# A graph attention layer: piece search by one histogram, table built from a pipelined loop with stores on another queue

## The chip, the cores and the metric

The kernel runs on one core of one Trainium2 chip. Its time is the device time of one execution in microseconds, the median of three runs. PE, DVE, ACT, POOL and SP are the engines TensorE, VectorE, ScalarE, GpSimd and SyncE; SPq, ACTq and POOLq are their instruction queues as issuers of DMAs.

## The reference

One layer of attention over a graph of 12500 nodes and 400000 edges, sorted by target `dst`, with four heads of 32:

```python
h = jnp.maximum(_layernorm(x, axis=-1), 0.0)
h = (h @ W_node.T).reshape(num_nodes, H, HD)
e = (edge_features @ W_edge.T).reshape(num_edges, H, HD)
h_src, h_tgt = h[src], h[tgt]
att = jnp.sum(jnp.concatenate([h_src, h_tgt, e], axis=-1) * a, axis=-1)
att = jnp.where(att > 0, att, 0.2 * att)
m = jnp.maximum(segment_max(att, tgt), 0.0)
ex = jnp.exp(att - m[tgt])
denom = segment_sum(ex, tgt) + (num_edges - deg)[:, None] * jnp.exp(-m)
h_prime = segment_sum((ex / denom[tgt])[:, :, None] * h_src, tgt)
return x + h_prime.reshape(num_nodes, H * HD)
```

The kernel needs a table with a row per node (the projected features and the source half of the attention, 132 numbers; the target half, 4 numbers, is kept apart) and, for each node, the position of its first edge in the sorted list.

## The kernel before

Nodes are padded to 12544 = 128 x 98: partition p holds the 98 nodes from 98p on, in 14 groups of 7. Edges are 128 runs of 3125, a run per partition, and each run is done in 125 chunks of 25.

**The prologue** builds the table and finds the first edges, both in one software-pipelined loop over the 14 groups.
- *Table.* SP loads x, two groups at a time (L306). DVE takes mean and variance (`moments`, L716), ACT the square root (`deviation`, L544), DVE normalizes (`normalize`, L734), PE transposes (`turn`, L475), ACT applies ReLU out of PSUM (`relu`, L550), PE projects (`project`, L482), ACT copies the rows out of PSUM (`take_rows`, L556) and issues the store of the group's rows (L563, on ACT's queue).
- *First edges.* `dst` is cut into 640 pieces of 625 edges. `compare` (L647) compares all first edges of the pieces (the heads) with the nodes of a group, PE sums the comparisons (`sum_pieces`, L466), and `find_piece` (L656) turns the sums into numbers of pieces. POOL fetches, for each node, the whole piece that holds its first edge, with one gather per node column (a probe, L402; 128 pieces, one per partition; 98 probes), into one of two buffers. ACT counts the edges below the node's number with a Sign activation that sums (`count_piece`, L537). A group's piece numbers wait until the probes of the group but one before have landed (L660); the probes wait until that group has been counted (L398).

**Behind the loop** SP writes zeros over `seeds`, an array in DRAM with a row per edge, in five stores of 1250 KB, and shifts the first edges by one partition (L332, a DMA of one number for each of 127 partitions), from which DVE works out the nodes' positions (L771 to L780). POOL waits for the table's stores (L427), gathers the table rows of chunk 0 with 25 gathers of 128 rows, then scatters the target halves into `seeds` (`place_seeds`, 98 scatters), and goes on with the chunks.

**The chunks** (125 of them): POOL gathers the rows of the source nodes, PE makes the edge scores, DVE adds, scans for the running maximum and the running sums, ACT does the exponentials and spreads factors, SP stores the running sums. **The tail** merges runs and gathers the last running sum of each node. Neither is touched by the change.

Order is that of the code: each engine runs its own program in order and semaphores join them. `pairwise` (L234) writes a loop with two buffers, the first and last steps written out and the rest a hardware loop. A `link` is a step of DVE that waits for the step before it.

Of the kernel before, what the change touches and what calls it, by code (L numbers as in the profile page):

```python
# [6 lines left out]
BF16 = mybir.dt.bfloat16  # L7
# [5 lines left out]
P = 128  # L13
# [20 lines left out]
ZERO_PARTS = 5  # L34


def gnn_kernel(nc, x, src, dst_runs, dst, heads, run_edges, feats, w_node, w_node_t, w_edge, a_cols, out):
# [12 lines left out]
    HEADS, HEAD = dst.shape  # L50
    QT = HEADS // P
    NG, NO = KT // GROUP, KT // OUT_GROUP
    assert HEADS == QT * P and RUN == T * CHUNK and T % 2 == 1 and N == KT * P and KT % (2 * GROUP) == 0
# [11 lines left out]
    running_v = running[0:E, :].rearrange("(p c) w -> p (c w)", p=P)  # L65
    x_v = x.rearrange("(p k) d -> p (k d)", p=P)
    out_v = out.rearrange("(p k) d -> p (k d)", p=P)

    with ExitStack() as ctx:
# [3 lines left out]
        def sem(name):  # L73
# [14 lines left out]
        group_i = sb("group_i", [P, GROUP, P], I32)  # L88
        group_id = sb("group_id", [P, GROUP, P])
        heads_i = sb("heads_i", [P, QT], I32)  # L90
        head = sb("head", [P, 2, QT])
        past = sb("past", [P, QT, GROUP, P], BF16)
        ones_b = sb("ones_b", [P, 1], BF16)
        signs = sb("signs", [P, 2, HEAD])
        piece = sb("piece", [P, KT])
        piece_i = sb("piece_i", [P, 2, GROUP], I32)
# [18 lines left out]
        mv = sb("mv", [P, 2, GROUP, 2])  # L115
        var = sb("var", [P, GROUP])
        dev = sb("dev", [P, 2, GROUP])
        rstd = sb("rstd", [P, GROUP])
        ht = sb("ht", [P, GROUP * D])
        tab = sb("tab", [P, 2, GROUP, RW])  # L120
# [35 lines left out]
        probe_rows = [dump[:, :, :, :].rearrange("p b c w -> p (b c w)")[:, 0:GROUP * HEAD].rearrange("p (i e) -> p i e", e=HEAD),  # L156
                      sums[:, :, :, :, :].rearrange("p b h w s -> p (b h w s)")[:, 0:GROUP * HEAD].rearrange("p (i e) -> p i e", e=HEAD)]
        probe_rows = [r.bitcast(I32) for r in probe_rows]
# [33 lines left out]
        def pair(name):  # L192
# [7 lines left out]
        x_first, x_next = pair("x_first"), pair("x_next")  # L200
        shifted, held, halved = sem("shifted"), sem("held"), sem("halved")
        located, pool_past, dve_past = sem("located"), sem("pool_past"), sem("dve_past")
        heads_moved, compared, pieces_summed, piece_ready, probe_in, probed = (
            sem("heads_moved"), sem("compared"), sem("pieces_summed"), sem("piece_ready"), pair("probe_in"), sem("probed"))
        x_stats, x_aggr, x_var, x_dev, x_rstd, x_normed = sem("x_stats"), sem("x_aggr"), sem("x_var"), sem("x_dev"), sem("x_rstd"), sem("x_normed")
        transposed, ht_ready, projected, tab_ready, table_out, tgt_kept = (
            pair("transposed"), sem("ht_ready"), sem("projected"), sem("tab_ready"), pair("table_out"), sem("tgt_kept"))
# [77 lines left out]
        def _(sp):  # L285
            sp.dma_start(heads_i[:, :], heads).then_inc(heads_in, 16)
# [7 lines left out]
            x_pairs = x_v.rearrange("p (a b n) -> p b a n", b=2, n=GROUP * D)  # L294
            x_to = [x_all[b].rearrange("p (a n) -> p a n", n=GROUP * D) for b in range(2)]

# [7 lines left out]
            def load_x(a, arrived):  # L304
                for b in range(2):
                    sp.dma_start(x_to[b][:, bass.ds(a, 1), :], x_pairs[:, b, bass.ds(a, 1), :]).then_inc(arrived[b], 16)  # L306

            load_x(0, x_first)
            load_x(1, x_next)
# [3 lines left out]
            with sp.Fori(0, NG // 2 - 2) as j:  # L313
                for b in range(2):
                    sp.wait_ge(x_next[b], 16 * (j + 1))
                sp.wait_ge(x_stats, 2 * j + 2)
                load_x(j + 2, x_next)


            sp.wait_ge(zeros_set, 1)  # L320
            for b in range(2):
                sp.wait_ge(table_out[b], 16 * NG // 2)
# [3 lines left out]

            for j in range(ZERO_PARTS // 2):
                zero_seeds(j)
# [4 lines left out]
            for j in range(ZERO_PARTS // 2, ZERO_PARTS):  # L333
                zero_seeds(j)
            for b in range(2):
                load_feats(b, b)
# [640 lines left out]
```

## Time and profile before

| | us |
|---|---|
| median of 3 runs | 4372.34 (4371.7 to 4374.97) |
| the profiled execution | 4376.61 |
| its span, first to last instruction | 4374.6 |
| busy POOL | 3266.4 (75% of the span) |
| busy DVE | 2343.9 (54%) |
| busy ACT | 1345.6 (31%) |
| busy PE | 800.0 (18%) |

The profile is of one execution. A group of instructions is shown as: line, engine, operation, output<-input, count, then total busy time and mean ns of one, then the engine's idle time ahead of them and what ended it (`issue` is time in which the engine waited for nothing that the profile shows). In the order of time a row has the start and the duration in us, the engine, the line and the operation, and in brackets the idle time before it with its releaser. A DMA row on SPq or ACTq is the issue, not the transfer. All indirect DMAs of POOL stand at lines L381 and L384, the two helpers. The granted clock is TensorE's, 1.00 for 2.4 GHz and 0.50 for 1.2 GHz.

### The profile page before, as it was taken

What the parts mean: (1) busy time and instruction counts of PE and PEld (TensorE: products, weight loads), DVE (VectorE), ACT (ScalarE), POOL (GpSimd) and SP (SyncE); (2) the same over time, 40 slices, a digit from 0 to 9 for tenths busy, and PEclk for the clock granted to TensorE, in tenths of its full rate; (3) what the DMA queues carried; (4) which work ended last, traced back from release to release, by engine and by line L of the source; (5) the groups of instructions that cost most, each with busy time, mean ns of one, the idle gap of its engine ahead of it and who ended that gap; (6) DMA issues with size and microseconds to landing.
All of it is one profiled execution on the core that took longest, in us unless ns stands there. A gap on an engine that the chain in (4) does not pass through costs nothing.

```text
span 4374.6 us, 20909 instructions
## 1 busy us (share of the span) xinstructions
PE 800.0 (18%) x4044; PEld 779.0 (18%) x4044; DVE 2343.9 (54%) x2990; ACT 1345.6 (31%) x969; POOL 3266.4 (75%) x3434
## 2 busy tenths in 40 slices
PE   4301212121212121212121212121212121212110
PEld 4201212121212121212121212121212121212110
DVE  7205555555555555555555555555555555555553
ACT  5402333333333333333333333333333333333330
POOL 6677777777777777777777777777777777777757
PEclk7555555555555555555555555555555555555555
DMA  8703444444444444444444444444444444444444
GB/s 260 242 2 109 152 127 152 127 152 128 151 128 151 128 152 127 152 127 152 127 152 127 152 127 152 128 152 127 152 128 151 128 151 128 151 128 150 128 140 141
DMA packets 225886, 616.65 MB, mean 141 GB/s; under 512 B 117056, under 2 KB 129856, under 8 KB 209232
## 3 DMA queue, kind: packets, MB, share of 16 engines
q1 hardware_dynamic: 98864, 359.93, 22.6%
q0 software_dynamic: 114240, 249.95, 21.3%
q10 hardware_dynamic: 12768, 6.62, 0.7%
q14 instruction: 10, 0.08, 0.0%
q8 instruction: 4, 0.07, 0.0%
HBM read 378.66 MB, written 237.57 MB: 141 GB/s over the span
## 4 chain that ended last, share of the span: by engine, by line
POOL 66%; issue 25%; DMA 4%; ACT 2%; DVE 2%; POOLq 0%; PE 0%; SPq 0%; ACTq 0%; DVEq 0%
POOL rows L381 62%; POOL dump L381 2%; POOL seeds L384 2%; DMA src_c<-in_src 1%; ACT dump L614 1%; DMA dump<-in_dst,piece_i 1%; DMA rows<-table,src_c 1%; ACT signs L541 1%; DMA dump<-running,last_idx 0%; DVE banks L864 0%; DVE past L651 0%; DVE sums L793 0%; DMA table<-tab 0%; POOLq L250 0%; PE banks L486 0%
## 5 line engine op out<-in xcount | busy, mean ns | idle before, releaser
L381 POOL DMA_INDIRECT rows<-table,src_c x3125 | 2955.4, 946 | 960.5 <-issue 946.2
L520 PE MATMUL banks<-wscore,feat_c 128*128 128x8 f32 x3250 | 714.4, 362 | 3314.6 <-DVE banks L864 3281.9
L520 PEld LDWEIGHTS banks<-wscore,feat_c 128*128 128x128 f32 x3250 | 702.7, 332 | 3326.4 <-DVE banks L864 3128.2
L793 DVE TENSOR_TENSOR_SCAN sums<-fade_w,banks 128x3432 f32<-128x3432 f32 (+1 forms) x126 | 913.4, 7249 | 4.3
L838 DVE TENSOR_TENSOR att<-att,rows 128x100 f32<-128x100 f32 (+1 forms) x126 | 43.5, 345 | 1595.9 <-DMA rows<-table,src_c 1595.9
L598 ACT ACTIVATE expd<-expo 128x100 f32<-128x100 f32 (+1 forms) x126 | 36.0, 286 | 2600.4 <-DVE expo L853 2600.4
L614 ACT ACTIVATE dump<-sums 128x3300 f32<-128x3300 f32 (+1 forms) x126 | 773.9, 6142 | 0.3 <-DVE sums L793 0.3
L864 DVE TENSOR_TENSOR banks<-rows,banks 128x3300 f32<-128x3300 f32 (+1 forms) x126 | 765.0, 6071 | 0.0
L606 ACT ACTIVATE fade_w<-fade 128x3432 f32<-128x3432 f32 (+1 forms) x126 | 383.4, 3043 | 83.4 <-DVE fade L860 83.4
L381 POOL DMA_INDIRECT dump<-running,last_idx x98 | 99.5, 1015 | 31.7 <-issue 28.4
L384 POOL DMA_INDIRECT seeds<-seed_val,seed_idx x98 | 94.9, 969 | 29.9 <-issue 29.9
L821 DVE COPY seed_s<-tgt_s 128x4 f32<-128x4 f32 x126 | 21.0, 166 | 139.4 <-DMA seed_c<-seeds 139.4
L381 POOL DMA_INDIRECT dump<-in_dst,piece_i x49 | 58.9, 1202 | 38.5 <-ACT signs L541 18.0
L381 POOL DMA_INDIRECT sums<-in_dst,piece_i x49 | 49.8, 1016 | 14.9 <-issue 14.9
L863 DVE COPY banks<-sums 128x132 f32<-128x132 f32 x126 | 51.9, 412 | 12.9
L858 DVE SCALAR_TENSOR_TENSOR expd<-expo,expd 128x100 f32<-128x100 f32 (+1 forms) x126 | 33.1, 262 | 39.6 <-ACT banks L599 39.6
L793 DVE TENSOR_TENSOR_SCAN top<-keep,att_s 128x104 f32<-128x104 f32 (+1 forms) x126 | 47.0, 373 | 10.0
L486 PE MATMUL banks<-wc,ht 128*128 128x136 f32 x196 | 45.3, 416 | 27.3 <-ACT ht L554 27.2
L793 DVE TENSOR_TENSOR_SCAN tgt_s<-keep,seed_s 128x104 f32<-128x104 f32 (+1 forms) x126 | 47.0, 373 | 4.3
L615 ACT ACTIVATE dump<-top 128x100 f32<-128x100 f32 (+1 forms) x126 | 48.9, 388 | 0.0
L541 ACT ACTIVATE signs<-dump,half_id 128x625 f32<-128x625 int32 x49 | 39.3, 804 | 30.9 <-DMA dump<-in_dst,piece_i 30.6
L907 DVE COPY fin_top<-dump 128x28 f32<-128x28 f32 x14 | 2.5, 182 | 81.9 <-DMA dump<-running,last_idx 81.9
(131 smaller groups left out, 766.9 us busy)
## 6 DMA issues: line engine op xcount, KB each, us to landing
running<-dump SPq DMA_DIRECT2D x124, 1700.0 KB, 6.5
feat_c<-in_feats SPq DMA_DIRECT2D x125, 832.0 KB, 8.1
rows<-table,src_c POOLq DMA_INDIRECT x3125, 2.5
rows<-in_x SPq DMA_DIRECT2D x21, 448.0 KB, 4.0
table<-tab ACTq DMA_DIRECT2D x14, 462.0 KB, 7.3
out<-fade_w SPq DMA_DIRECT2D x14, 448.0 KB, 4.6
seeds<-blank SPq DMA_DIRECT2D x5, 1250.0 KB, 8.0
seed_c<-seeds SPq DMA_DIRECT2D x125, 50.0 KB, 6.9
```

Source lines behind the costliest of these rows:

```text
L381: return pool.indirect_dma_start(to, None, rows_of, bass.IndirectOffsetOnAxis(ap=idx, axis=0))
L384: return pool.indirect_dma_start(rows_of, bass.IndirectOffsetOnAxis(ap=idx, axis=0), values, None)
L486: last = pe.matmul(banks[:, 4 + i // 3, (i % 3) * RW:(i % 3 + 1) * RW], ht[:, i * P:(i + 1) * P], wc[:, :], start=True, stop=True)
L520: last = pe.matmul(banks[:, 7, SCORES + i * 2 * H:SCORES + (i + 1) * 2 * H], feat_c[:, b, i, :], wscore[:, :, :].rearrange("p a h -> p (a ...
L541: act.activation(signs[:, (b + i) % 2, :], probe_rows[b][:, i, :], ACT.Sign, bias=half_id[:, bass.ds(s * GROUP + i, 1)], scale=-1.0, accum ...
L606: act.activation(narrow4(fade_w[:, b, :, :, :], slots), narrow(fade[:, b, :, :], slots)[:, :, None, :].to_broadcast([P, H, HW, slots]), AC ...
L614: act.activation(dump[:, b, 0:hi - lo, 0:W].rearrange("p c (h w) -> p h w c", h=H), narrow4(sums[:, b, :, :, :], slots)[:, :, :, 1:slots], ...
L615: act.activation(dump[:, b, 0:hi - lo, W:RW].rearrange("p c h -> p h c"), narrow(top[:, b, :, :], slots)[:, :, 1:slots], ACT.Copy).then_in ...
L793: return dve.tensor_tensor_scan(dst_ap, factors, plus, 0.0, ALU.mult, combine)
L838: dve.tensor_tensor(att_t, att_t, rows_h[:, :, HD, :], ALU.add).then_inc(scored, 1)
L863: dve.tensor_copy(terms_t[:, :, :, 0], sums_old[:, :, :, old])
L864: dve.tensor_tensor(terms_t[:, :, :, 1:slots], rows_h, share_t[:, :, None, :].to_broadcast([P, H, HW, n]), ALU.mult).then_inc(terms_ready, 1)
```

## The change

- **Heads histogram.** The piece search is done once for all nodes. Pieces have 250 edges (1600 of them), and SP loads their first edges straight out of `dst`, 1600 single numbers on 80 partitions. A head is split into partition and column of its node (rounding by a large constant); DVE marks in two bf16 arrays which partition it belongs to and before which columns it lies, PE sums 20 products of the two, a small matmul adds the partitions before, and one step writes all 98 columns of piece numbers.
- **Probes** go out in one straight row, into six buffers instead of two. Counting is done three groups behind (`LATER`).
- **Table.** Moments and deviations run four groups ahead (`AHEAD`). DVE, not ACT, copies the rows out of PSUM, into four buffers instead of two, and SP issues the stores. `ht` has two buffers. PE turns group g before it projects g-1. The whole of x is loaded at once by 14 loads.
- **Order.** The boundaries of the runs (`find_boundaries`) come behind the table on DVE. On SP the zeros follow the table and the target table, all five together, with the first loads of features behind them and the shift after that.

```diff
+PROBES = 6
+PIECE = 250
+PIECE_PARTS = 80
+LATER = 3
+AHEAD = 4
+TABS = 4
...
@@ SP @@
-            sp.dma_start(heads_i[:, :], heads).then_inc(heads_in, 16)
+            sp.dma_start(heads_i[:, :], first_of_pieces).then_inc(heads_in, 16)
...
-            load_x(0, x_first)
-            load_x(1, x_next)
+            for g in range(NG):
+                sp.dma_start(x_all[g % 2][...], x_v[:, g * GROUP * D:(g + 1) * GROUP * D]).then_inc(x_in[g], 16)
...
+            for g in range(NG):
+                sp.wait_ge(tab_ready, g + 1)
+                sp.dma_start(table_v[:, g * GROUP:(g + 1) * GROUP, :], tab[:, g % TABS, :, 0:W]).then_inc(table_out[g % TABS], 16)
+            sp.wait_ge(tgt_kept, NG)
+            sp.dma_start(tgt_table_v, tgt_all[:, :, :].rearrange("p k h -> p (k h)")).then_inc(tgt_out, 16)
...
+            for j in range(ZERO_PARTS):
                 zero_seeds(j)
             for b in range(2):
                 load_feats(b, b)
+            sp.wait_ge(located, 1)
+            sp.dma_start(fe[0:P - 1, KT:KT + 1], fe[1:P, 0:1]).then_inc(shifted, 16)
...
@@ POOL @@
+            pool.wait_ge(piece_ready, 1)
+            for s in range(NG):
+                at_least(pool, probed, GROUP * (s - PROBES + 1))
                 for i in range(GROUP):
-                    gather(probe_rows[b][:, i, :], dst, piece_i[:, b, i:i + 1]).then_inc(probe_in[b], 16)
+                    gather(probe_rows[s % PROBES][:, i, :], pieces, piece_i[:, s * GROUP + i:s * GROUP + i + 1]).then_inc(probe_in[s % PROBES], 16)
...
@@ PE @@
+            for q in range(QT):
+                last = pe.matmul(banks[:, 7, 0:KT + 1], in_part[:, q, :], before_column[:, q, :], start=(q == 0), stop=(q == QT - 1))
+            last.then_inc(counted, 1)
+            pe.wait_ge(later_ready, 1)
+            pe.wait_ge(parts_taken, 1)
+            pe.matmul(banks[:, 6, 0:1], later[:, :], in_parts[:, :], start=True, stop=True).then_inc(earlier_counted, 1)
...
+            turn(0, 0, 0)
+            for g in range(1, NG):
+                turn(g, g % 2, g // 2)
+                project(g - 1)
             project(NG - 1)
...
@@ ACT @@
+            for g in range(AHEAD):
+                deviation(g)
+            act.wait_ge(halved, 1)
+            for g in range(NG):
+                relu(g)
+                if g + AHEAD < NG:
+                    deviation(g + AHEAD)
+                if g >= LATER:
+                    count_piece(g - LATER)
+            for s in range(NG - LATER, NG):
+                count_piece(s)
...
@@ DVE @@
+            def find_pieces():
...
+                link(head_step, dve.tensor_scalar(head_part[:, :], heads_i[:, :], 1.0 / KT, 0.5 / KT - 0.5, ALU.mult, ALU.add))
+                link(head_step, dve.tensor_scalar(head_whole[:, :], head_part[:, :], ROUND, None, ALU.add))
+                link(head_step, dve.tensor_scalar(head_first[:, :], head_whole[:, :], -ROUND, float(KT), ALU.add, ALU.mult))
+                link(head_step, dve.tensor_tensor(head_column[:, :], heads_i[:, :], head_first[:, :], ALU.subtract))
+                dve.tensor_tensor(in_part[:, :, :], first_id[0:QP, None, :].to_broadcast([QP, QT, P]),
+                                  head_first[:, :, None].to_broadcast([QP, QT, P]), ALU.is_equal).then_inc(parts_marked, 1)
+                dve.tensor_tensor(before_column[:, :, :], column_id[:, None, :].to_broadcast([QP, QT, KT + 1]),
+                                  head_column[:, :, None].to_broadcast([QP, QT, KT + 1]), ALU.is_gt).then_inc(columns_marked, 1)
...
+                dve.tensor_scalar(piece_i[:, :], banks[:, 7, 0:KT], earlier[:, 0:1], 0.0, ALU.add, ALU.max).then_inc(piece_ready, 1)
...
+            def take_rows(g):
+                i = g % TABS
+                dve.wait_ge(projected, g + 1)
+                at_least(dve, table_out[i], 16 * (g // TABS))
+                dve.tensor_copy(tab[:, i, 0:GROUP - 1, :].rearrange("p (a i) w -> p a (i w)", i=3), banks[:, 4:6, 0:3 * RW])
+                dve.tensor_copy(tab[:, i, GROUP - 1, :], banks[:, 6, 0:RW]).then_inc(tab_ready, 1)
...
+            find_pieces()
+            spread_weights()
+            for g in range(AHEAD):
+                moments(g)
+            place_weights()
+            for g in range(NG):
+                normalize(g)
+                if g + AHEAD < NG:
+                    moments(g + AHEAD)
+                if g:
+                    take_rows(g - 1)
+            take_rows(NG - 1)
+            find_boundaries()
```

What one round of the loop is on DVE before, at the group whose moments are taken as the third (`past` are the comparisons with the heads, `st` and `mv` the moments, `xn` the normalized x):

```order
L651 TENSOR_SCALAR past<-group_id,head 128x896 [waits pieces_summed,heads_moved]
L651 TENSOR_SCALAR past<-group_id,head 128x896 x4
L654 TENSOR_SCALAR head<-head 128x5
L723 BN_STATS st<-rows 128x6 [waits x_normed,x_next0]
L723 BN_STATS st<-rows 128x6 x6
L728 BN_AGGR mv<-st 128x2 [waits x_stats]
L728 BN_AGGR mv<-st 128x2 x6
L732 TENSOR_SCALAR var<-mv 128x7 [waits x_aggr,x_dev]
L659 TENSOR_SCALAR piece<-banks 128x7 [waits pieces_summed]
L661 TENSOR_SCALAR piece_i<-banks 128x7 [waits probe_in0]
L737 RECIPROCAL rstd<-dev 128x7 [waits x_normed,x_dev]
L741 TENSOR_SCALAR xn<-fade_w,mv,rstd 128x128 [waits x_rstd]
```

And the same group's round now (`tab` is a buffer of table rows, `tgt_all` the target halves):

```order
L711 RECIPROCAL rstd<-dev 128x7 [waits x_dev]
L715 TENSOR_SCALAR xn<-fade_w,mv,rstd 128x128 [waits x_rstd]
L715 TENSOR_SCALAR xn<-fade_w,mv,rstd 128x128 x6
L700 BN_STATS st<-fade_w 128x6 [waits x_aggr,x_in5]
L700 BN_STATS st<-fade_w 128x6 x6
L704 BN_AGGR mv<-st 128x2 [waits x_stats]
L704 BN_AGGR mv<-st 128x2 x6
L707 TENSOR_SCALAR var<-mv 128x7 [waits x_aggr]
L723 COPY tab<-banks 128x816 [waits projected]
L724 COPY tab<-banks 128x136
L726 COPY tgt_all<-tab 128x28 [waits tab_ready]
```

The comparisons and the piece numbers with their wait for `probe_in` have left the round, and the copies out of PSUM, which wait for `projected`, have come into it, behind the moments of a group four ahead.

SP before, from the end of the loads of x to the feature loads (`seeds<-blank` are the zeros, `fe<-fe` the shift):

```order
L313 REGISTER_ALU
L313 COMPARE_AND_BRANCH
L325 DMA seeds<-blank 128x2500 [waits table_out1,table_out0,zeros_set]
L325 DMA seeds<-blank 128x2500
L330 DMA tgt_table<-tgt_all 128x392 [waits tgt_kept]
L332 DMA fe<-fe 127x1 [waits located]
L325 DMA seeds<-blank 128x2500 x3
L302 DMA feat_c<-in_feats 128x1664 x2
```

SP now, from the last loads of edge numbers to the store of the first edges:

```order
L316 DMA src_c<-in_src 128x25
L317 DMA dst_c<-in_dst_runs 128x26
L330 DMA table<-tab 128x7x132 [waits tab_ready] x14
L332 DMA tgt_table<-tgt_all 128x392 [waits tgt_kept]
L335 DMA seeds<-blank 128x2500 [waits zeros_set]
L335 DMA seeds<-blank 128x2500 x4
L320 DMA feat_c<-in_feats 128x1664 x2
L343 DMA fe<-fe 127x1 [waits located]
L345 DMA first_edge<-fe_i 128x98 [waits nodes_placed]
```

The stores of the table have come onto SP, and the shift has moved from between the zeros to behind all five and both feature loads.

## Rows read from the trace of the kernel before

**Rows 1.** Groups by line, whole span; the columns are explained below the table above.
```profile
L381 POOL DMA_INDIRECT rows<-table,src_c x3125 | 2955.4, 946 | 960.5 <-issue 946.2
...
L384 POOL DMA_INDIRECT seeds<-seed_val,seed_idx x98 | 94.9, 969 | 29.9 <-issue 29.9
```

**Rows 2.** Order of time, 145 to 215 us: start, duration, what, idle time before.
```profile
167.90 0.38 ACTq L563 DMA_DIRECT2D table<-tab  x1
...
174.54 0.83 SPq L325 DMA_DIRECT2D seeds<-blank  x2
...
175.29 0.94 POOL L381 DMA_INDIRECT rows<-table,src_c  x1 [8.50 <-DMA table<-tab]
...
180.33 0.76 SPq L332 DMA_DIRECT2D fe<-fe  x1
...
184.87 0.26 DVE L772 TENSOR_TENSOR deg<-fe 128x98 f32<-128x98 f32 x1 [4.56 <-DMA fe<-fe]
...
187.09 0.21 ACT L590 ACTIVATE seed_idx<-seed_at 128x7 int32<-128x7 f32 x1 [7.41 <-DVE last_at L780]
...
197.07 0.17 DVE L789 MEMSET sums<- 128x132 f32 x1 [9.73 <-DMA seeds<-blank]
...
207.75 1.00 POOL L384 DMA_INDIRECT seeds<-seed_val,seed_idx  x1 [0.30 <-issue]
```

**Rows 3.** Groups by line and shape, the first 200 us.
```profile
L541 ACT ACTIVATE signs<-dump,half_id 128x625 f32<-128x625 int32 x49 | 39.3, 804 | 30.9 <-DMA dump<-in_dst,piece_i 30.6 <-issue 0.3
...
L559 ACT ACTIVATE tab<-banks 128x816 f32<-128x816 f32 x14 | 11.7, 836 | 8.3 <-PE banks L486 8.3
```

**Rows 4.** Order of time, DVE alone, 56 to 82 us.
```profile
70.55 0.17 DVE L661 TENSOR_SCALAR piece_i<-banks 128x7 int32<-128x7 f32 x1 [4.77 <-DMA dump<-in_dst,piece_i]
...
72.87 3.06 DVE L651 TENSOR_SCALAR past<-group_id,head 128x896 bf16<-128x896 f32 x5
...
79.22 1.89 DVE L741 TENSOR_SCALAR xn<-rows,mv,rstd 128x128 f32 x7
```

**Rows 5.** Order of time, POOL alone, 50 to 145 us.
```profile
72.57 3.50 POOL L381 DMA_INDIRECT sums<-in_dst,piece_i  x1 [0.30 <-issue]
...
79.83 0.95 POOL L381 DMA_INDIRECT dump<-in_dst,piece_i  x1 [0.30 <-issue]
```

**Rows 6.** Order of time, all engines, the first 120 us.
```profile
0.75 0.38 SPq L286 DMA_DIRECT2D heads_i<-in_heads  x1
...
2.39 0.26 DVE L640 CAST head<-heads_i 128x5 f32<-128x5 int32 x1 [2.39 <-DMA heads_i<-in_heads]
...
10.75 1.65 POOL L381 DMA_INDIRECT dump<-in_dst,piece_i  x1 [5.99 <-DVE piece_i L661]
...
17.77 1.44 DVE L723 BATCH_NORM_STATS2 st<-rows 128x6 f32<-128x128 f32 x7
...
20.06 1.44 DVE L723 BATCH_NORM_STATS2 st<-fade_w 128x6 f32<-128x128 f32 x7
...
36.19 1.89 PE L486 MATMUL banks<-wc,ht 128*128 128x136 f32 x14
...
39.97 0.98 PE L479 MATMUL banks<-ident,xn 128*128 128x128 f32 x7 [1.89 <-DVE xn L741]
```

**Rows 7.** Of the page: DMA queues, then DMA issues.
```profile
q10 hardware_dynamic: 12768, 6.62, 0.7%
...
out<-fade_w SPq DMA_DIRECT2D x14, 448.0 KB, 4.6
```

**Rows 8.** One line's instructions, durations in ns as min/median/max.
```profile
L919 DVE TENSOR_TENSOR fade_w<-dump,d x14: 1091/1092/1093, 4247.9 to 4368.8; 128x896 f32<-128x896 f32 x14
```

**Rows 9.** Order of time, PE alone, 56 to 82 us.
```profile
57.99 3.54 PE L486 MATMUL banks<-wc,ht 128*128 128x136 f32 x14 [1.94 <-ACT ht L554]
...
73.08 1.75 PE L479 MATMUL banks<-ident,xn 128*128 128x128 f32 x7 [3.11 <-DVE xn L741]
```

**Rows 10.** PE alone in one stretch: length, busy, granted clock, DMA share, GB/s.
```profile
65.60:157.00 91.40, 48.42 (x413) 0.50 0.86 257
```

More of the change, by code:

```diff
@@ L285, in _ @@
         def _(sp):
-            sp.dma_start(heads_i[:, :], heads).then_inc(heads_in, 16)
+            with nc.allow_non_contiguous_dma("one element of each piece"):
+                sp.dma_start(heads_i[:, :], first_of_pieces).then_inc(heads_in, 16)
             sp.dma_start(wn[:, :], w_node).then_inc(weights_in, 16)
@@ L423, in place_seeds @@
                 gather(tail_end_i[:, :], first_edge, tail_next_i[:, :]).then_inc(tail_end_in, 16)
-            for b in range(2):
-                pool.wait_ge(table_out[b], 16 * NG // 2)
+            for i in range(TABS):
+                pool.wait_ge(table_out[i], 16 * len(range(i, NG, TABS)))
             def gather_chunk(t, b, before):
@@ L465, in _ @@
         def _(pe):
-            def sum_pieces(g, b, before):
-                pe.wait_ge(compared, g + 1)
-                at_least(pe, piece_ready, g)
-                for i in range(GROUP):
-                    for q in range(QT):
-                        last = pe.matmul(banks[:, 7, i:i + 1], past[:, q, i, :], ones_b[:, :], start=(q == 0), stop=(q == QT - 1))
-                last.then_inc(pieces_summed, 1)
             def turn(g, b, before):
                 pe.wait_ge(x_normed, g + 1)
-                at_least(pe, ht_ready, 2 * g)
+                at_least(pe, ht_ready, 2 * (g - 1))
                 for i in range(GROUP):
@@ L507, in turn_and_project @@
-            def turn_and_project(g, b, before):
-                if not (isinstance(g, int) and g == 0):
-                    project(g - 1)
-                turn(g, b, before)
-            pairwise(pe, NG, sum_and_prepare, turn_and_project, more=2)
+            pe.wait_ge(parts_marked, 1)
+            pe.wait_ge(columns_marked, 1)
+            for q in range(QT):
+                last = pe.matmul(banks[:, 7, 0:KT + 1], in_part[:, q, :], before_column[:, q, :], start=(q == 0), stop=(q == QT - 1))
@@ L580, in _, with deviation @@
-            pairwise(act, NG, deviation, relu_and_count, more=2, after=2)
-            for g in range(NG - 2, NG):
-                count_piece(g, g % 2, g // 2)
+                    k = s * GROUP + i
+                    at_least(act, probed, k - 1)
+                    act.activation(signs[:, k % 2, :], probe_rows[s % PROBES][:, i, :], ACT.Sign, bias=half_id[:, k:k + 1], scale=-1.0,
+                                   accum_out=below[:, k:k + 1]).then_inc(probed, 1)
+            def deviation(g):
+                act.wait_ge(x_var, g + 1)
+                act.activation(dev[:, g, :], var[:, g, :], ACT.Sqrt).then_inc(x_dev, 1)
@@ L713, in find_boundaries, with moments @@
                 dve.tensor_scalar(same[:, :], banks[:, 6, 0:P], tail_id[:, 0:1], None, ALU.is_equal).then_inc(same_ready, 1)
-            def moments(g, b, before):
-                if isinstance(g, int) and g < 2:
-                    dve.wait_ge(x_first[b], 16)
-                else:
-                    dve.wait_ge(x_next[b], 16 * before)
-                at_least(dve, x_normed, g - 1)
+            def moments(g):
+                dve.wait_ge(x_in[g], 16)
+                at_least(dve, x_aggr, g)
```

241 lines of the change are left out of this document (89 added, 152 removed).

## The prediction

> **What bounds the kernel now.** I read the groups by line first, then the order of time round the places where POOL waits. Over the span one group is nearly everything [rows 1]: the 3125 gathers of table rows take 2955.4 us, with 960.5 us of gaps before them, of which 946.2 are the fixed gap of POOL's own issue. So a gather costs about 1.25 us, and the 98 scatters into the seeds cost (94.9 + 29.9) / 98 = 1.27 us each. From its first gather of table rows POOL does not stop: 3907.4 us for the 3125 (8.5 us of their gaps lie before the first), 124.8 for the scatters, 2.5 for two single gathers; 175.29 + 4034.7 = 4210.0, and the last 164.6 us of the span are the tail. The change touches neither the chunks nor the tail. What it can move is the moment of the first gather of table rows (call it T, now 175.29 [rows 2]), and gaps between that gather and the scatters.
>
> T is set by the building of the table: the last store is issued at 167.90, has landed at 174.5, and POOL starts 0.8 us behind that; it had been idle for 8.50 us, since 166.8 [rows 2]. The build is slow because three things are coupled in it. Each probe of 128 pieces fetches 320 KB, the counting of one takes ACT 804 ns [rows 3], and there are two buffers: DVE stood 4.77 us in front of the next piece numbers for the landing of the probes before [rows 4], and those numbers stand ahead of the normalizing in DVE's order. The 3.06 us of comparing per group [rows 4] also lie in it; a gather that began just before one took 3.50 us [rows 5]. Fourteen groups from about 22 us to 168 are 10.4 us each.
>
> **Start of the probes.** POOL's first probe is at 10.75 [rows 6]. After the change it needs the one histogram. Its edges are 1600 single numbers from scattered places (100 per DMA engine) instead of 128 short rows, which landed 1.6 us after their issue at 0.75 [rows 6]. No row has such a load. Bounds: no dearer than now, 2.4; or the price of a packet of the table's store, 0.7% x 4374.6 x 16 / 12768 = 38 ns [rows 7], times 100 = 3.8 us more, 6.2. I take 4.5. The shift of 127 single numbers landed within 4.56 us of its turn with other traffic ahead of it [rows 2], which speaks against worse. Four linked steps of 0.2 us: 5.3. The two comparisons have 2560 and 1980 elements; two-tensor operations run at 1092 ns for 896 [rows 8], 1.22 ns each, so 3.1 and 2.4: 10.8. Twenty short bf16 matmuls and five small steps in a row on PE and DVE: about 3.5 (an estimate, small instructions taking 0.17 to 0.26 us in rows 4 and 6): 14.3. POOL starts a probe some 1 us later: 15.3, with ends 12.5 and 18. Then 98 probes at 1.25 and 0.7 more for the first (1.65 instead of 0.95 [rows 6]): POOL is free at 138.5. T can't be before about 138.7. This floor holds if probes never wait: six buffers let them run five groups ahead, and a count of 250 numbers can't cost more than the 804 ns for 625, with room for 7 x 0.8 = 5.6 us in a round.
>
> **Start of the table.** Behind the histogram DVE spreads the weights (0.9 us, six small instructions), takes moments of four groups at 20.06 - 17.77 = 2.29 us each [rows 6], and places the weights (0.5, four): 14.3 + 0.2 + 0.9 + 9.2 + 0.5 = 25.1. The first group has no rows to take: 1.89 + 0.25 to normalize and 2.3 for the next moments, so group 1 is normalized from 29.6. x is loaded by then: 14 loads in a row are 6.4 MB, and four of them are needed.
>
> **One round of the table.** Now a closed chain: normalize g (0.25 + 1.89 [rows 4]), turn g and project g-1 on PE, take the rows of g-1 on DVE, normalize g+1. The moments lie beside PE's work, ReLU and counts on ACT too. The rows are copied by DVE instead of ACT (836 ns for the large piece [rows 3]); at 1.22 ns each its 816 elements are 1.00, the 136 some 0.25, the target part 0.15: 1.4, and two handovers add 0.2. PE's part depends on its clock. At 1.2 GHz: 3.54 + 1.75 [rows 9]; at 2.4 GHz: 1.89 + 0.98 [rows 6]. A round is 2.14 + 0.2 + 1.4 + 5.29 = 9.0 or + 2.87 = 6.6.
> The Trainium skill's page "VectorE: DVE Perf Modes", section "The TRN2 errata", speaks against this move: a copy out of PSUM has a fixed part of 120 cycles of 0.96 GHz and one cycle per fp32 element on DVE. From that page the copies would be 0.98 and 0.27 us (estimate), against 1.00 and 0.25 above: the same sum. That it was 0.84 on ACT, off this chain, the trace shows.
>
> The clock stood at 0.50 from 65.6 to 157 us while PE was busy 48.4 of 91.4 us, 53% [rows 10]; before and after that there were bursts at the full level [rows 6]. In the new round PE is busy 5.3 of 9.0 us, 59%, in one piece, with a pause of 3.7 us. That is a little more favourable than before, not steady work. I take a quarter of the way from the low to the full level: 8.4 us.
>
> **T.** Group 13 is normalized from 29.6 + 12 x 8.4 = 130.4; its round ends 8.4 later; then the last projection (3.1) and its two copies (1.2): 143.1; issued at 143.2. The store goes through SP, whose queue holds nothing else by then. It lands after 4.6 us, as the stores of 448 KB at the end do [rows 7], not 6.6, since probes of 128 KB in place of 320 no longer fill the engines: 147.8. POOL 0.8 later: T = 148.6. At the low level throughout: 29.6 + 13 x 9.0 + 3.5 + 1.2 + 5.5 = 156.8. At the full level: 29.6 + 13 x 6.6 + 1.9 + 1.2 + 5.5 = 124.0, so the floor of 138.7 decides.
> The gain is 175.3 - 148.6 = 26.7 us; its ends are 18.5 and 36.6.
>
> **What is behind T.** Scatters begin 32.5 us behind T (207.75 - 175.29 [rows 2]). They need the zeros and the node positions. Zeros are now the last on SP, but their start follows the table's last store issue, 5.4 us before T, where before it was 0.75 before T. Zeros took from 174.54 to 196.9, 22.4 us [rows 2]: done at T + 17. The shift now stands behind all zeros and two loads of features (1.7 MB, some 4.5 us): landed by T + 22, plus 2.5 us of node steps (184.87 to 187.09 [rows 2]) T + 24.5. Cover left: 8 us. Behind the last ReLU (at about 135) 28 counts are left; at the full 0.8 us, twice what 250 numbers should need, they end at 158, which is T + 9 and ahead of the shift's turn. If these covers were gone, each microsecond behind T + 32.5 would be one of the span. The boundaries moved behind the table (3.3 us of DVE) lie beside this. All at nothing.
>
> **Sum.** The profiled execution has 4376.6 us around its span of 4374.6, 4.3 over the median of 4372.3; the 2.0 us outside the span stay. Its time would be 4349.9; against the median, 4345.6.
>
> **Rivals.**
> 1. The full clock carries the table and the probes decide: POOL has no gap before T, gain 36.6, 4335.7. For: the round has a pause of 3.7 us only. Against: the long stretch at 0.50 with 53% busy [rows 10]. 0.20.
> 2. The low clock throughout, or copies and waits dearer by 0.5 us a round: gain 12 to 19, 4353 to 4360. For: rows 10. Against: bursts did come. 0.20.
> 3. The gain is eaten: DVE's normalizing holds POOL's descriptors as comparing did (3.50 us [rows 5]). If each of the fourteen blocked POOL for its 1.89 us, the probes would end at 165, T = 166, gain 9, 4363; with further slips no change. Against: the probe at 79.83 took 0.95 with normalizing beside it from 79.22 to 81.11 [rows 4, 5]. 0.06.
> The Trainium skill's "GPSIMD Engine Reference", table of section 1, says that SBUF access is shared with VectorE and contended by DVE's two-port modes and by instructions with two SBUF inputs. By that rule normalizing should block as comparing does; this trace shows it for comparing only.
> 4. Slower: the load of single numbers. Everything hangs on it, table and probes. I took 2.1 us over the present landing; at (26.7 + 2.1) / 100 = 0.29 us per number and engine the gain is gone, and at 0.5 the time is 4372.3 + 50 - 28.8 = 4393.5. Against: the 127 numbers of the shift, at most 4.56 us / 127 = 36 ns each [rows 2]. 0.04.
>
> **How the numbers follow.** The forecast (T between 143 and 153) has 0.50, its own range 4340 to 4350. Two in ten left out: the low end is rival 1 with probes 2 us earlier, 4334; the high end is in rival 2, 4358. A measurement of this kernel can tell 0.2%, 8.7 us, from no change. Faster by more than that: the forecast, rivals 1 and 2, and half of rival 3, 0.93; the other half of rival 3 within it, 0.03; rival 4 slower, 0.04.
>
> **What would show it.** First probe near 15 us; first gather of table rows near 149; its releaser the last table store, with POOL idle about 10 us before it. A round (normalize to normalize) of 8 to 9 us, PE in one piece in it. Probes of 0.95 us without one of 3.5. From T to the first scatter 32.5 us, with no wait but issue, and the tail 164.6 us long. I am wrong if POOL waits for probes' buffers, for the shift or for the zeros, if the round is far from 8.4, or if the chunks' pace changes from 1.25 us per gather.

## The result: 0.63% less, from a table whose last store is issued 33 us earlier

The changed kernel takes 4345.18 us (median of 4 runs, 4344.56 to 4349.26), the kernel before beside it 4373.66 (4 runs, 4371.7 to 4375.68): ratio 0.9937, 95% interval 0.992 to 0.9954. In two of the later sets of runs, each on one chip, the same pair differed by 33.1 us (there the changed kernel had a little unused memory, below) and by 36.7 us.

The profiled execution of after took 4349.26 us, with a span of 4347.5. Busy over the span and the costliest groups, from the page:

```profile
PE 781.7 (18%) x3576; PEld 763.9 (18%) x3576; DVE 2324.4 (53%) x2930; ACT 1298.1 (30%) x927; POOL 3257.6 (75%) x3435
...
L388 POOL DMA_INDIRECT rows<-table,src_c x3125 | 2960.7, 947 | 955.9 <-issue 935.1
...
L391 POOL DMA_INDIRECT seeds<-seed_val,seed_idx x98 | 95.2, 971 | 29.9 <-issue 29.9
```

These answer to [rows 1]. The chunks are as they were; their gathers are the 3125 of 947 ns. Now the place where the time went, the order of time from 131 us on, answering to [rows 2]:

```profile
131.29 3.62 SPq L330 DMA_DIRECT2D table<-tab  x2
...
134.23 0.29 DVE L724 COPY tab<-banks 128x136 f32<-128x136 f32 x1
...
135.55 5.75 SPq L335 DMA_DIRECT2D seeds<-blank  x5
...
135.98 0.95 POOL L388 DMA_INDIRECT dump<-in_dst,piece_i  x1 [0.30 <-issue]
...
140.29 0.95 POOL L388 DMA_INDIRECT rows<-table,src_c  x1 [3.36 <-DMA table<-tab]
...
147.29 0.77 SPq L343 DMA_DIRECT2D fe<-fe  x1
...
162.96 0.26 DVE L750 TENSOR_TENSOR deg<-fe 128x98 f32<-128x98 f32 x1 [15.70 <-DMA fe<-fe]
...
165.22 0.21 ACT L572 ACTIVATE seed_idx<-seed_at 128x7 int32<-128x7 f32 x1 [18.56 <-DVE last_at L758]
...
172.81 1.00 POOL L391 DMA_INDIRECT seeds<-seed_val,seed_idx  x1 [0.30 <-issue]
```

The last rows are copied at 134.5, their store has landed at 139.5 and releases POOL, which makes its first gather of table rows at 140.29 (this moment is T, as in the prediction; 175.29 before). Its last probe began at 135.98 and POOL then waited 3.36 us, so the probes are only 3.4 us ahead of the table. The scatters begin at T + 32.5 as before, with no wait.

T came 35.0 us earlier, but this profiled span is only 27.1 shorter. Of the missing 7.9 us, 6.1 are the pace of the chunks: from T to the last gather of table rows 4033.8 us before and 4039.9 after, 312.62 against 313.09 us per 250 gathers. The other 1.8 are in the tail (165.5 and 167.3 us from the start of that gather to the end of the span). The last gather of table rows before, and after:

```profile
4209.12 0.94 POOL L381 DMA_INDIRECT rows<-table,src_c  x1 [0.30 <-issue]
```

```profile
4180.23 0.95 POOL L388 DMA_INDIRECT rows<-table,src_c  x1 [0.30 <-issue]
```

The first experiments ask whether the change has made the chunks slower.

### The profile page after: what moved, and what is told of

It is laid out like the page before. It is cut to its first block, busy times and chain, and to the rows that moved or that the text cites. A ratio compares the mean times of both kernels' runs of the same rounds, so it can differ in the third digit from the quotient of the medians.

```text
span 4347.5 us, 19395 instructions
## 1 busy us (share of the span) xinstructions
PE 781.7 (18%) x3576; PEld 763.9 (18%) x3576; DVE 2324.4 (53%) x2930; ACT 1298.1 (30%) x927; POOL 3257.6 (75%) x3435
## 4 chain that ended last, share of the span: by engine, by line
POOL 52%; issue 22%; DMA 11%; ACT 8%; DVE 5%; PE 1%; SPq 1%; POOLq 0%; ACTq 0%; DVEq 0%
POOL rows L388 48%; DMA src_c<-in_src 7%; ACT dump L596 7%; DMA rows<-table,src_c 3%; POOL seeds L391 2%; POOL dump L388 1%; PE banks L482 1%; DMA dump<-running,last_idx 1%; DVE xn L715 1%; SPq L357 0%; PE banks L475 0%; DVE top L771 0%; DVE att L816 0%; ACT expd L580 0%; DVE expd L836 0%
## 5 line engine op out<-in xcount | busy, mean ns | idle before, releaser
L388 POOL DMA_INDIRECT dump<-in_dst,piece_i x56 | 53.5, 955 | 26.3 <-issue 15.8
L836 DVE SCALAR_TENSOR_TENSOR expd<-expo,expd 128x100 f32<-128x100 f32 (+1 forms) x126 | 33.1, 262 | 39.7 <-ACT banks L581 39.7
L388 POOL DMA_INDIRECT sums<-in_dst,piece_i x42 | 40.0, 953 | 12.8 <-issue 12.8
## 6 DMA issues: line engine op xcount, KB each, us to landing
seeds<-blank SPq DMA_DIRECT2D x5, 1250.0 KB, 12.7
```

The source lines that it names most:

```text
L388: return pool.indirect_dma_start(to, None, rows_of, bass.IndirectOffsetOnAxis(ap=idx, axis=0))
```

## The experiments

Eleven kernels, in three sets; those of one set ran on one chip, beside the kernel before (medians 4376.56 of 13 runs, 4386.49 of 14, 4384.36 of 7). The first set has the two with unused memory, rows by ACT and the doubled zeros; the second the two with two buffers, the one-group look-ahead and the added PE work; the third the last three.

### Is it where the buffers lie? No

Kernel before, with 6080 unused bytes per partition:

```diff
+        unused = sb("unused", [P, 1520])
```

> The kernel before, with 6080 unused bytes of SBUF ahead of the chunk buffers, so that these lie where the changed kernel has them. In the changed kernel 250 gathers of table rows take 313.1 us, before 312.65, which over 3225 gathers and scatters is 6 us of the 35 us that the earlier first gather should give. Theory of the addresses: 250 gathers take 313.1 here too, and the time is 6 us over the kernel before, about 4379.5. Rival, the pace belongs to the execution or to something else in the program: 312.65 and no difference, 4373.5.

4374.97 us (10 runs), ratio 0.9996 (0.9986 to 1.0006): no change. T was at 172.64, and 250 gathers took 312.68 us, not 313.1.

Changed kernel, with 2112 unused bytes:

```diff
+        unused = sb("unused", [P, 528])
```

> The changed kernel with 2112 unused bytes of SBUF ahead of the chunk buffers, so that they lie 8192 bytes from where the kernel before has them. Theory of the addresses: if what counts is the place modulo a power of two, 250 gathers take 312.65 us and the time is 6 us less, about 4339. If absolute addresses or something else counts: 313.1, and 4345.

4343.46 us (4341.98 to 4344.9), 0.9923 (0.9907 to 0.994); T 141.82. On this chip the pace was 312.68 us per 250 gathers in the padded kernel before and 312.74 in this one, and from T to the last gather 4034.6 and 4035.1 us. T differed by 30.8 us and the medians by 31.5. By itself the 312.74 would fit the theory of the addresses; what speaks against it, beside the padded kernel before, are the two changed kernels without unused memory on this chip (the next one and the doubled zeros below), at 312.68 and 312.74 too. So where both kernels were profiled in one set, the change doesn't alter the pace of the chunks. What made it 313.09 in the first profile of the changed kernel is not shown.

### Is the new loop of the table what made it fast? No

First the copies alone given back to ACT (behind its ReLU of the next group), with the stores left on SP:

```diff
@@ ACT @@
+                if g:
+                    take_rows(g - 1)
@@ DVE @@
-                if g:
-                    take_rows(g - 1)
```

> The changed kernel, but ACT copies the table rows out of PSUM again (behind the ReLU of the next group and ahead of the counting); the stores stay on SP. Theory, the chain normalize, turn, project, copy on DVE sets the round of 7.97 us, and the decoupled probes carry the gain: without the copy on DVE, normalizing runs ahead, the round is ACT's 6.2 us until counting catches up with the probes, the last store is issued near 125 to 130, POOL has no gap ahead of its first gather of table rows, which starts at 137.5 (now 140.3): about 2.8 us faster than the changed kernel, 4342.5. Rival, the copy by DVE is what gives the gain: the round is 9 us or more and the first gather near 155, about 4360.

4340.16 us (4338.63 to 4340.95), 0.9917 (0.99 to 0.9934), 3.3 us under the padded changed kernel beside it. POOL in this kernel:

```profile
135.57 0.95 POOL L388 DMA_INDIRECT dump<-in_dst,piece_i  x1 [0.30 <-issue]
136.82 0.94 POOL L388 DMA_INDIRECT rows<-table,src_c  x1 [0.30 <-issue]
```

POOL no longer waits for the table: a probe is followed at once by the first gather of table rows. Rounds fell to 3.3 to 5.5 us at first. Later ACT, with its counts, had caught up with the probes and stood up to 5.4 us in front of their landing, and two rounds took 11 us. Even so the last projection came 20 us before that of the changed kernel (131.40):

```profile
110.85 3.51 PE L482 MATMUL banks<-wc,ht 128*128 128x136 f32 x14 [8.97 <-ACT tab L559]
```

Then nearly the whole old loop: ACT copies and issues the stores, two buffers for rows, one for ReLU's output, project before turn, two groups of look-ahead. Histogram, short pieces and six buffers stay:

```diff
-AHEAD = 4
-TABS = 4
+AHEAD = 2
+TABS = 2
@@ PE @@
-                turn(g, g % 2, g // 2)
-                project(g - 1)
+                project(g - 1)
+                turn(g, g % 2, g // 2)
@@ ACT @@
+                take_rows(g)
...
+                act.dma_start(table_v[:, g * GROUP:(g + 1) * GROUP, :], tab[:, i, :, 0:W]).then_inc(table_out[i], 16)
```

> The changed kernel with the table's loop put back nearly as it was: ACT takes the rows behind its counts and issues the stores, two buffers for table rows, one for ReLU's output, PE projects group g-1 before it turns group g, moments two groups ahead. The histogram, the pieces of 250 and the six probe buffers stay. Theory (the old loop was slow only because it shared probes, piece numbers and comparisons with the search; freed from them it is as fast as the new one or faster): its chain is ReLU 1.0, project 3.5, turn 1.75 at the low clock and 0.3 of handovers, 6.6 us a round, under the 8.75 us of seven probes. So the last probe (136) decides: first gather of table rows at 137, time 3 to 4 us under the changed kernel. Rival (the table needed its own part of the change, the four buffers, the copies on DVE and the stores on SP): rounds over 9 us, first gather at 150 or later, time 8 us or more over the changed kernel.

4341.99 us (4341.92 to 4342.21), against 4347.68 (4346.19 to 4348.93) of the changed kernel beside it: 5.7 us faster, and the two don't overlap. To the kernel before 0.9903 (0.9886 to 0.9919). T 136.87, with POOL in one piece again. A round of it on PE:

```profile
64.67 3.08 PE L479 MATMUL banks<-wc,ht 128*128 128x136 f32 x14 [3.22 <-ACT ht L549]
67.54 1.45 PE L472 MATMUL banks<-ident,xn 128*128 128x128 f32 x7
70.55 1.89 PE L479 MATMUL banks<-wc,ht 128*128 128x136 f32 x14 [1.56 <-ACT ht L549]
...
76.43 3.54 PE L479 MATMUL banks<-wc,ht 128*128 128x136 f32 x14 [3.23 <-ACT ht L549]
```

5.88 us from projection to projection whether PE takes 2.8 or 4.5 us: ACT sets it, with seven counts at 0.49 (3.4), the rows (1.3) and ReLU (1.1), and not the chain of 6.6 us through PE that the expectation named. Most rounds were like this one; two took over 10 us, in which ACT waited for probes to land. The table's last store was issued at 118.0, 18 us before POOL was through with its probes. What the theory said of T holds (137 expected, 136.87), and the rival (the table needed its own part of the change) falls: that part cost 6 us.

### What the buffers and the short pieces are worth

```diff
-PROBES = 6
+PROBES = 2
```

> The changed kernel with two probe buffers instead of six; pieces stay at 250 edges. Theory, the buffers decouple POOL from the table's rounds: probes of group s now wait for the counting of s-2, which stands three rounds behind its table group; one group of probes per round of 8 us from 53 us on, the last one behind the loop, from about 142 to 151. First gather of table rows at 151 instead of 141, the time 10 us longer, about 4354. Rival, short pieces alone do it and buffers are idle capacity: first gather at 141, 4344.

4371.17 us (4369.23 to 4371.52), 0.9961 (0.9947 to 0.9975); T 160.48 where 151 was expected. POOL waits twice:

```profile
53.48 0.95 POOL L388 DMA_INDIRECT dump<-in_dst,piece_i  x1 [22.13 <-ACT signs L540]
...
151.72 0.94 POOL L388 DMA_INDIRECT sums<-in_dst,piece_i  x1 [1.95 <-ACT signs L540]
```

The first count stands behind the fourth ReLU in ACT's order (`LATER` is 3), so POOL sat from 31 to 53. After that it went at its own 1.25 us a probe and never won that back: 53.5 + 84 x 1.25 + 1.6 = 160.1. I had priced the wait as a rate and not as one loss at the start; the time, expected 10 us over the changed kernel, can't be set against it here, since that kernel did not run in this set. With `LATER` at 1 it might be smaller; that wasn't tried.

```diff
-PROBES = 6
-PIECE = 250
+PROBES = 2
+PIECE = 625
```

> The changed kernel with two probe buffers and pieces of 625 edges, both as before the change; the one histogram, the table's loop and the queues stay. Theory, long probes cost by their landing (6.7 us behind the issue) and their counting (5.6 us per group): two groups in flight need 0.8 + 8.75 + 6.7 + 5.6 = 22 us, 11 per group, so the last probes start near 176 and the first gather of table rows near 186, later than before the change (175): about 4385, slower than the kernel before. Rival, the length of the pieces doesn't matter, only the buffers: as with two short ones, first gather 151, 4354. A third: the gain lies in the single histogram and the table's loop, first gather 141.

4381.81 us (10 runs), 0.9989 (0.9979 to 0.9999): 4.7 us under the kernel before, hardly a difference. T 172.95, where 186 was expected. The waits from 20 to 176 us, of POOL (in total, times, longest):

```profile
POOL dump L388 <- ACT signs L540: 36.6, 6, 23.4
...
POOL sums L388 <- ACT signs L540: 6.0, 2, 5.0
```

and one of the counts that release it:

```profile
106.64 0.82 ACT L540 ACTIVATE signs<-dump,half_id 128x625 f32<-128x625 int32 x1 [6.51 <-DMA dump<-in_dst,piece_i]
```

42.6 us of waits explain T: 10.0 for the first probe + 122.5 for 98 probes + 42.6 less the 2.4 of issue gaps in them = 172.7. It was expected to be slower than the kernel before and isn't. Histogram and new table loop were both in this kernel. Without more buffers and shorter pieces they gave next to nothing. Six buffers with long pieces, and six buffers and short pieces without the histogram, were not tried, so the parts have a price only in the order in which they were taken away here.

### Are the transfers behind T covered?

Five more stores of 1250 KB each go ahead of the features and the shift on SP, into memory that nothing reads. POOL does not wait for them; only SP does, at the end of the kernel:

```diff
@@ SP @@
+            for j in range(ZERO_PARTS):
+                sp.dma_start(extra_v[...], zeros).then_inc(extra_zeroed, 16)
...
+            sp.wait_ge(extra_zeroed, 16 * ZERO_PARTS)
```

> The changed kernel with five more stores of 1250 KB behind the zeros on SP's queue, into an array that nothing reads, ahead of the loads of features and the shift. Theory, the shift waits in the queue for all that is ahead of it and has 7.6 us of cover (positions staged at 165.2, first scatter at 172.8): it lands some 17 us later, POOL waits some 10 us ahead of its first scatter, and the time is 10 us longer, about 4355. Rival, the shift isn't held by the queue or the cover is larger: no wait, 4345.

4355.07 us (4353.94 to 4355.91), 11.6 over the padded changed kernel. The node positions' first step and, with it, all behind it are late:

```profile
182.01 0.26 DVE L756 TENSOR_TENSOR deg<-fe 128x98 f32<-128x98 f32 x1 [37.12 <-DMA fe<-fe]
...
184.17 0.21 ACT L578 ACTIVATE seed_idx<-seed_at 128x7 int32<-128x7 f32 x1 [40.08 <-DVE last_at L764]
...
185.34 0.99 POOL L397 DMA_INDIRECT seeds<-seed_val,seed_idx  x1 [10.80 <-issue]
```

T was 142.38 and the first scatter at T + 43.0 instead of T + 32.5. The same row stands at 162.96 in the changed kernel, T + 22.7, and at T + 39.6 here: the shift came 17 us later, the scatters 10.5, so 6.5 us were cover. In the changed kernel `seed_idx` begins at 165.22 and the scatters at 172.81, 7.6 us later. Here, where the scatters wait for it, they begin 1.2 us behind it; the rest, 6.4 us, is the same cover.

### The clock and the look-ahead

```diff
-AHEAD = 4
+AHEAD = 1
```

> The changed kernel with moments and deviations one group ahead instead of four. Theory, the lead isn't needed: moments lie beside PE's work and a deviation is ready some 4 us ahead of its use; the first normalizing starts 3 x 2.18 = 6.5 us sooner, the round stays at 8 us, the last store is issued near 128, and POOL goes from its last probe straight on: first gather at 137, 4 us faster than the changed kernel, about 4340. Rival, the deviation gets onto the chain: the round is 8.5 us or more and the first gather at 141 or later, 4344 or more.

4348.77 us (4347.85 to 4350.04), 0.9911 (0.9895 to 0.9928); T 137.74, 0.9 us behind the probes. The first transposes came at 19.65 (26.46 in the changed kernel), and the round was 8.05 us. Starting late was all that the four groups did. The changed kernel did not run in this set, so the expected 4 us show in T alone, which is 2.6 to 5.2 us before that of its three profiles.

Twelve more transposes of the identity behind each projection, into an unused part of PSUM:

```diff
+                for i in range(FILL):
+                    pe.transpose(banks[:, 7, 256:256 + P], ident[:, :], ident[:, :])
```

> The changed kernel with 12 transposes of the identity into an unused piece of PSUM behind each projection, so that PE pauses less (its pause is 3.55 us; they take 1.7 us at the full level, 3.0 at the low one). Theory, the pause lets the clock fall and PE's 4.4 us per round are 37% of the way from the low level (5.3) to the full one (2.9): filled, the clock stands at 1.00 nearly all the time, the round is 6.5 us, and the first gather is bound by the last probe, at 137: about 4340. Rival, the clock doesn't follow this work or the fill delays the next turn: rounds of 8 us or more, 4344 or more.

4347.97 us (4346.61 to 4349.98), 0.991 (0.9894 to 0.9927). PE alone, 65 to 130 us (length, busy, granted clock, DMA share, GB/s), first of the changed kernel, then of this one:

```profile
65.00:130.00 65.00, 36.30 (x176) 0.72 0.63 160
```

```profile
65.00:130.00 65.00, 38.09 (x276) 0.86 0.76 197
```

The round fell from 7.98 to 6.84 on average and the last projection began at 116.4 instead of 131.4. (The stretch thus holds 12 us behind the table in the second row; up to 112 us the clocks are 0.72 and 0.89.) T, 137.25, was that of the last probe. So extra PE work did buy clock: it lay in PE's pause behind the projection (1.47 us for the twelve), and the real matmuls fell from 4.39 to about 3.2 us a round. But the clock was not at 1.00 all the time, and about every third projection still took 2.6 to 2.9 us instead of 1.8. Beyond the probes it is worth nothing.

### The same kernel again, and the best version

The changed kernel unchanged, in the third set:

> The changed kernel, unchanged, beside the two others of this set and the kernel before. Theory (the table's loop sets the first gather of table rows, POOL's pace is that of the execution): first gather of table rows between 140 and 142.5 us, last probe at 136, the kernel before less this one 27 to 31 us in the medians. Rival (the change itself slows the chunks by a fraction of a nanosecond per gather, which the profiled pair would suggest, 312.62 and 313.09 us per 250 gathers): the pace of this run again 0.4 to 0.5 us per 250 gathers above that of a profile of the kernel before taken on the same chip, and the difference of the medians 6 us under the gain in the first gather.

4347.68 us, 0.9915 (0.9899 to 0.9932). T 142.98, from the same wait with another length:

```profile
142.98 0.94 POOL L388 DMA_INDIRECT rows<-table,src_c  x1 [6.71 <-DMA table<-tab]
```

T is 0.5 us over the range expected, and the medians differ by 36.7, not 27 to 31. The pace was 313.02, as in the two others on this chip (313.07 and 313.10). No profile of the kernel before was taken here, so the rival is answered by its other sign: it wanted a difference of the medians 6 us under the gain in T, and it is 4 us over the 32.3 against the first profile of before. What these 4 us are stays open.

Then the version that the runs pointed to: rows by ACT, look-ahead 1, and a quicker histogram:

```diff
+                dve.tensor_tensor(before_column[...], ..., ALU.is_gt).then_inc(columns_marked, 1)
+                for half in range(2):
+                    part = slice(half * QT // 2, (half + 1) * QT // 2)
+                    dve.tensor_tensor(in_part[:, part, :], ..., ALU.is_equal).then_inc(parts_marked, 1)
+                dve.tensor_copy(node_id[:, :], node_i[:, :]).then_inc(ids_ready, 1)
@@ PE @@
+                if q == QT // 2:
+                    pe.wait_ge(parts_marked, 2)
```

> The version that the runs so far point to: ACT takes the rows instead of DVE, moments one group ahead, stores stay on SP; and the histogram starts sooner: the steps on the heads stand ahead of the casts of node_id and half_id (2.27 us beside POOL's clearing of blank), and PE begins with the first half of in_part while DVE makes the second. Theory (the probes' 122 us from the first one are now the floor): the first probe comes 1.0 to 2.5 us sooner than at 13.9, between 11.4 and 12.9, the last probe and the first gather of table rows move by the same amount, to 134.3 to 135.8; time 4.5 to 7.5 us under the changed kernel. Rival (the heads land only at about 4.4, so that only the split of in_part helps): first probe at 13.0 to 13.3, first gather at 136, 4 us under the changed kernel.

4340.44 us (4339.65 to 4340.97), 0.9899 (0.9882 to 0.9915), 7.2 us under the changed kernel. Order of time in it:

```profile
4.07 0.18 DVE L653 TENSOR_SCALAR head_part<-heads_i 80x20 f32<-80x20 int32 x1 [2.16 <-DMA heads_i<-in_dst]
...
9.85 0.20 DVE L663 CAST node_id<-node_i 128x99 f32<-128x99 int32 x1
...
12.73 1.11 POOL L388 DMA_INDIRECT dump<-in_dst,piece_i  x1 [8.51 <-DVE piece_i L671]
...
134.58 0.95 POOL L388 DMA_INDIRECT dump<-in_dst,piece_i  x1 [0.30 <-issue]
135.83 0.94 POOL L388 DMA_INDIRECT rows<-table,src_c  x1 [0.30 <-issue]
```

The heads have landed at 4.0, the first probe is 1.16 us earlier than 13.89, and T lies between the two expectations (the theory's range ended at 135.8, the rival said 136). It and the old loop are within 1.6 us of each other, the size of its gain in T of 1.0.

## Right in the time, wrong in the length of the build

The forecast was 4345.6 and the time 4345.18. T was predicted at 148.6, within 143 to 153, and measured at 140.29 (141.82 and 142.98 in the two other profiles): outside that range each time. Point by point:

- **What bounds it**: right. POOL waited for the table's last store, and the rest of the span kept its shape.
- **Heads and first probe**: 15.3 predicted, 13.89 measured. The 1600 numbers land at 4.0 (seen in the last kernel above), 3.3 us behind their issue; 4.5 was near. The comparisons took 2.82 and 2.21 us for 3.1 and 2.4, PE 1.83.

```profile
13.89 1.11 POOL L388 DMA_INDIRECT dump<-in_dst,piece_i  x1 [9.59 <-DVE piece_i L658]
```

- **Start of the table**: group 1 is normalized from 28.2, 29.6 predicted, by the same 1.4 us.
- **The round**: the term that was mis-sized. 8.4 predicted, (123.90 - 28.18) / 12 = 7.98 measured, 5.1 us over twelve rounds. One round (rows of PE, DVE and SP on its chain):

```profile
59.92 1.88 DVE L715 TENSOR_SCALAR xn<-fade_w,mv,rstd 128x128 f32<-128x128 f32 x7
...
61.86 1.76 PE L475 MATMUL banks<-ident,xn 128*128 128x128 f32 x7 [3.55 <-DVE xn L715]
63.41 3.38 PE L482 MATMUL banks<-wc,ht 128*128 128x136 f32 x14
...
66.83 1.01 DVE L723 COPY tab<-banks 128x816 f32<-128x816 f32 x1 [2.84 <-PE banks L482]
67.75 0.29 DVE L724 COPY tab<-banks 128x136 f32<-128x136 f32 x1
...
68.07 0.36 SPq L330 DMA_DIRECT2D table<-tab  x1
...
68.40 1.98 DVE L715 TENSOR_SCALAR xn<-rows,mv,rstd 128x128 f32<-128x128 f32 x7
```

  The chain is the predicted one, and its parts on DVE too (PE pauses 3.55 us; 3.7 was said). PE took 4.39 us on average, where "a quarter of the way" from 5.29 to 2.87 had given 4.7; it was 37% of the way, with a granted clock of 0.72 from 65 to 130 us against 0.50 in that stretch before [rows 10]. That quarter was a choice between two ends, and rows could not fix it.
- **The end of the build**: 12.7 us from the last normalizing to the last copy predicted, 10.6 measured (the last projection took 1.86 us, the full clock, not 3.1). The store landed in 5.0, 4.6 predicted. With the other terms: 1.4 + 5.1 + 2.1 - 0.4 = 8.2 us of 8.3.
- **Probes never wait**: right. Six buffers were never missed, and the count of 250 numbers takes 0.50.
- **Behind T**: right. 8 us of cover predicted, 7.6 between `seed_idx` and the scatters, of which 6.4 to 6.5 can be used, and doubled zeros used it up as the step had it.
- **The rest of the span unchanged**: right for the kernel, by the first set, but not for the two profiled executions that the forecast compares: their pace differs by 6.1 us and their tails by 1.8. Together they made up for nearly all of the 8.3 in T. In the set where the pace was equal the gain was 31.5 against a forecast of 26.7. The hit of 0.4 us is therefore partly chance. The three executions of the changed kernel without a profile took 4344.56 to 4345.64, about 4 us less than the profiled one; whether they saved it before T or in the chunks isn't known.
- **Rivals**: 1 (the probes decide) came within 3.4 us of being true (5.2 and 6.7 in the two other profiles) and is true in the kernels above whose table is ready sooner. 2 (the low clock throughout): no. 3 (normalizing holds POOL's descriptors): no. While DVE normalized at 59.92 and 68.40, the probes were

```profile
59.24 0.95 POOL L388 DMA_INDIRECT sums<-in_dst,piece_i  x1 [0.30 <-issue]
60.49 0.95 POOL L388 DMA_INDIRECT sums<-in_dst,piece_i  x1 [0.30 <-issue]
61.75 0.95 POOL L388 DMA_INDIRECT sums<-in_dst,piece_i  x1 [0.30 <-issue]
...
69.27 1.06 POOL L388 DMA_INDIRECT dump<-in_dst,piece_i  x1 [0.30 <-issue]
```

  at most 0.11 us longer, and of all 98 none took over 1.11; that normalizing should block as comparing does was not borne out. 4 (the load of single numbers): no; 3.3 us against 1.6 for the old heads is, as an estimate, 17 ns for each of 100 numbers per engine, where 290 would have eaten the gain.
- **What the prediction did not see** is that the change's two halves pull against each other. It gave the copies on DVE as a term of the round and noted that on ACT they lie off the chain, but never priced the round with them left there. With them there most rounds took about 6 us or less, and the table was done well ahead of the probes.

On the copies the rule weighed in the prediction (the Trainium skill, "VectorE: DVE Perf Modes", section "The TRN2 errata") gave an estimate of 0.98 and 0.27 us; the trace has 1.01 and 0.29 and agrees.

## What to carry to other kernels

When two jobs are coupled in one loop, uncouple them first and then look again at which of them is the longer; the rework of the other may cost and not gain. Here T went from 173 (histogram and new loop, two buffers of long pieces) to 160 (short pieces), to 140 to 143 (six buffers), and to 137 when the old loop of the table came back. In a closed chain of PE, copy, normalize, every copy on the chain counts in full; an engine beside the chain takes it for nothing as long as its own round (here ACT's 5.88 us) stays under the bound of the others. A stall at the start of the engine that is the bound, like the 22 us with two buffers, was not won back.

## What the runs showed of the hardware

- The pace of POOL's gathers isn't one number. 250 of them took 312.68 to 312.74 us in the four profiles of the first set, of both kernels; 313.04 in one and 313.4 to 313.5 in the three others of the second, all of changed kernels; 313.02 to 313.10 in the third. Each set ran on one chip. So the pace differs from set to set, and in the second set by nearly as much within it; whether the chip or the execution sets it isn't shown. Over 3125 gathers it is up to 10 us, a third of the change's gain. Whoever subtracts the spans of two profiles has to look at it first.
- A DVE cast took eleven times as long beside a POOL memset. In the changed kernel:

```profile
2.06 2.24 POOL L402 MEMSET blank<- 128x2500 f32 x1
2.08 2.28 DVE L639 CAST node_id<-node_i 128x99 f32<-128x99 int32 x1
```

  The same cast took 0.20 us in the last kernel above, at 9.85, when the memset was over. The memset took 2.18 us there, so it was hardly slowed. That the memset is the cause was not tested by itself.
- Work that nobody needs made PE faster: the granted clock rose from 0.72 to 0.89 between 65 and 112 us. How busy PE is doesn't tell the clock by itself: in that stretch the kernel with the old loop had PE busy 28.4 us at 0.61, the changed kernel 25.5 us at 0.72.
